# One core, cross attention with a routed feed-forward block: the kernel rewritten with prepared layouts, a folded layer norm, and routing done tile by tile

### What is the reference?

```python
# x (2,1024,256); ctx (2,77,256); 8 experts of 256 rows each; float32
x = x + xattn(layernorm(x), ctx)          # relu projections W, softmax over 77, times ctx
h = layernorm(x)
y1 = ln(h + mha(h))                       # 4 heads; attention runs over the two batch entries
gates = softmax(y1 @ wg); idx = argmax(gates)          # top 1 of 8
loc = cumsum(onehot(idx)) position in its expert; keep = loc < 256
disp = rows of y1 put at slot idx*256 + loc
ye = (disp @ w1 + b1) @ w2 + b2           # no nonlinearity between w1 and w2
y2 = ln(y1 + where(keep, gate * ye[slot], 0))
out = x + y2
```

### Which lines change?

- The host hands over x token-major and feature-major, W, in_proj and out_proj transposed, w1 and w2 of an expert interleaved in one 2 MB block, and tables of constants; the transposes of these on the chip go.
- The first layer norm isn't applied: W is centred (`wc`), x goes to TensorE as it is, and the reciprocal deviation scales the scores.
- The query bias becomes 4 extra score columns, the value and output biases become one row `bo2`, the two-way softmax becomes a tanh.
- The router's logits are 8 extra columns of the value and output projections; y1 isn't transposed and has no matmul of its own.
- Each pair is routed in its own step (`choose`, `router_places`, `route`) and scattered in the step after next; the program is unrolled, with the w12 matmuls of one step set by a table.
- b12 is 8 matmuls of 32 columns each in four column positions and one addition. `zn` moves from VectorE to ScalarE.

More of the change, by code:

```diff
@@ L29, with block_kernel @@
 P = 128
+L, D, NJ, E, H, HD, S2, FT = 2, 256, 8, 8, 4, 64, 77, 8
+CAP = 256
+PW = L * D
+GC = D + E
+WIN = 3 * D + E + H
+DW = 2 * D + 2
+GATE, TOK = 2 * D, 2 * D + 1
+T = L * NJ
+NTOK = 4096
 EPS = 1e-5
 NEG = -10000.0
[L32 to L52, removed]
+C_ID, C_TOK, C_REV, C_SGN, C_PLACE, C_END = 0, 128, 144, 160, 176, 208
+K_DIAG, K_G1, K_BQ, K_WG, K_BV, K_BO, K_BE1, K_END = 0, 2, 4, 12, 28, 284, 540, 796
+R_BO, R_G1, R_BE1, R_G2, R_BE2 = range(5)
+UNITS = [(8, 8, 0)] + [(2, 6, 4)] * 7 + [(6, 8, 0), (8, 6, 0)]
+def block_kernel(nc, x_tok, x_fm, wx, ctx_fm, ctx_nat, mask, win, wnat, wo, cols, rows_in, b1p, w12in, b2, cst_in, out, xdisp):
     with ExitStack() as ctx:
@@ new lines, in block_kernel @@
+        disp = sb("disp", [P, T, DW])
+        disp_lj = disp[:, :, :].rearrange("p (l j) w -> p l j w", l=L)
+        disp_f = disp[:, :, :].rearrange("p t w -> p (t w)")
+        zero = disp[:, T - 2:T, :].rearrange("p t w -> p (t w)")
+        zo, zt = disp_f[:, 0:NJ * PW], disp_f[:, NJ * PW:2 * NJ * PW]
+        ring = sb("ring", [P, 2, 2, FT, D])
+        w12 = sb("w12", [P, E, 2, D])
+        b12p = sb("b12p", [P, E, D])
+        wx_sb, wc = sb("wx_sb", [P, 2, D]), sb("wc", [P, 2, D])
+        ctxT, ctx_sb = sb("ctxT", [P, 2, L * S2]), sb("ctx_sb", [S2, L, D])
@@ new lines, in block_kernel @@
+        x2n = sb("x2n", [P, 2, L * S2])
+        mask_i, nmask = sb("mask_i", [P, L * S2], I32), sb("nmask", [P, L, S2])
+        win_sb = sb("win_sb", [P, 2, WIN])
+        wo_sb = sb("wo_sb", [P, 2, GC])
+        rows = sb("rows", [P, 5, D])
+        bo2 = sb("bo2", [P, GC])
+        nbwg = sb("nbwg", [P, E])
+        g1wg = sb("g1wg", [P, 2, E])
+        cst = sb("cst", [P, C_END])
+        ident = cst[:, C_ID:C_ID + P]
+        tokc = cst[:, C_TOK:C_TOK + T]
+        revc = cst[:, C_REV:C_REV + 16].rearrange("p (l e) -> p l e", l=L)
@@ new lines, in block_kernel @@
+        xres = sb("xres", [P, 2, L, D])
+        h_sb = sb("h_sb", [P, 2, L, D])
+        hb = sb("hb", [P, 2, L, GC])
+        hT = sb("hT", [P, 2, L * P])
+        hd = sb("hd", [P, 2, P])
+        kvd = sb("kvd", [P, 2, D])
+        v1c = sb("v1c", [P, GC + E + H])
+        prod = sb("prod", [P, L, D])
+        dsc, s8, th, pr = [sb(n, [P, L, H]) for n in ("dsc", "s8", "th", "pr")]
+        o_sb = sb("o_sb", [P, L, D])
+        oT = sb("oT", [P, 2, L * P])
+        r_sb = sb("r_sb", [P, L, GC])
@@ L61, in bank @@
+        nl = sb("nl", [P, 2, L, E])
+        gmin, gsum, first = sb("gmin", [P, 2, L]), sb("gsum", [P, 2, L]), sb("first", [P, L])
+        gex = sb("gex", [P, L, E])
+        rank = sb("rank", [P, L, E])
+        hot = sb("hot", [P, 2, 2, L, E], BF16)
+        runs = sb("runs", [P, NJ + 1, 2, L, E], BF16)
+        pick = sb("pick", [P, 2, L, E])
+        loc = sb("loc", [P, 2, L])
+        over = sb("over", [P, L])
+        slot = sb("slot", [P, L, NJ], I32)
         def bank(name):
             return ctx.enter_context(nc.psum_tensor(name, [P, 512], F32))
-        x_sb = sb("x_sb", [P, NJ * PW])
@@ L117, in block_kernel @@
[L117 to L128, removed]
@@ L143, in block_kernel @@
[L143 to L152, removed]
@@ new lines, in block_kernel @@
+        s_wx, s_ctx, s_cst, s_k, s_wn, s_win, s_wo, s_rows, s_b1, s_b2, s_mask = [sem(n + "_loaded") for n in (
+            "wx", "ctx", "cst", "cols", "wnat", "win", "wo", "rows", "b1", "b2", "mask")]
+        s_xf = [sem(f"xf_loaded{i}") for i in range(3)]
+        s_xt = [sem(f"xt_loaded{i}") for i in range(3)]
+        s_w = [sem("w_loaded0"), sem("w_loaded1")]
+        s_c256, s_const, s_tri, s_zero, s_eps, s_zb = [sem(n) for n in (
+            "c256_ready", "const_ready", "tri_ready", "zero_ready", "eps_ready", "b12_zeroed")]
@@ L202, in block_kernel @@
+        s_st = {n: sem(f"stats_{n}_ready") for n in "xhybz"}
         s_var = {n: sem(f"var_{n}_ready") for n in "xhybz"}
@@ new lines, in store_base @@
+            def store_base(j):
+                sp.wait_ge(s_based, j + 1)
+                sp.dma_start(out_t[:, :, j], x_sb[:, j]).then_inc(s_bst, 16)
+            load_w(2)
+            load_w(3)
+            store_base(0)
+            load_w(4)
+            store_base(1)
+            load_w(5)
+            store_base(2)
+            load_w(6)
+            store_base(3)
+            store_base(4)
+            load_w(7)
+            store_base(5)
+            store_base(6)
+            sp.wait_ge(s_scat, 16 * T)
@@ new lines, in scatter @@
+            def scatter(j):
+                pool.wait_ge(s_slot, j + 1)
+                if j:
+                    pool.wait_ge(s_scat, 16 * L * j)
+                for l in range(L):
+                    pool.indirect_dma_start(out=xdisp, out_offset=bass.IndirectOffsetOnAxis(ap=slot[:, l, j:j + 1], axis=0),
+                                            in_=disp[:, l * NJ + j, :], in_offset=None,
+                                            bounds_check=E * CAP - 1, oob_is_err=False).then_inc(s_scat, 16)
@@ new lines, in _ @@
+            pool.memset(zero, 0.0).then_inc(s_zero, 1)
+            for k in range(NJ + 3):
+                if 3 <= k:
+                    if k == 3:
+                        pool.wait_ge(s_zd, 16 * E)
+                        pool.wait_ge(s_cst, 16)
+                        pool.tensor_copy(disp[:, :, TOK], tokc).then_inc(s_tok, 1)
+                        pool.wait_ge(s_tok, 1)
+                    scatter(k - 3)
+                if k == NJ + 2:
+                    break
+                if k + 1 < NJ:
+                    rstd("x", k + 1)
+                if 0 <= k - 1 < NJ:
+                    if k == 1:
+                        pool.wait_ge(s_rows, 16)
+                        pool.wait_ge(s_bo2, 2)
+                    biased_h(k - 1)
+                if 0 <= k - 2:
+                    rstd("y", k - 2)
+                if 0 <= k - 1 < NJ:
+                    gate_parts(k - 1)
+                if k < NJ:
+                    rstd("h", k)
+                if 0 <= k - 2:
+                    rstd("b", k - 2)
+                    minus_mean(k - 2)
+                if k < NJ:
+                    if k == 0:
+                        pool.wait_ge(s_rows, 16)
+                    kept_rows(k)
+                if 0 <= k - 2:
+                    without_expert(k - 2)
+                    run_counts(k - 2)
@@ new lines, in kvd_copy, with tanh, gates @@
+            def kvd_copy(j):
+                act.wait_ge(s_kp, j + 1)
+                if j:
+                    act.wait_ge(s_o, j)
+                copy(kvd[:, :, :].rearrange("p k d -> p (k d)"), KV[:, :], s_kvd)
+            def tanh(j):
+                act.wait_ge(s_s, j + 1)
+                act.activation(th[:, :, :], s8[:, :, :], ACT.Tanh, scale=0.5 * HD ** -0.5).then_inc(s_th, 1)
+            def gates(j):
+                act.wait_ge(s_gmin, j + 1)
+                for l in range(L):
+                    last = act.activation(gex[:, l, :], nl[:, j % 2, l, :], ACT.Exp, scale=-1.0, bias=gmin[:, j % 2, l:l + 1],
+                                          accum_out=gsum[:, j % 2, l:l + 1])
+                last.then_inc(s_gex, 1)
@@ new lines, in base_norm, with w12_copy @@
+            def base_norm(j):
+                act.wait_ge(s_nmb, j + 1)
+                if j:
+                    act.wait_ge(s_zw, j)
+                for l in range(L):
+                    last = act.activation(zn[:, l, :], disp[:, l * NJ + j, 0:D], ACT.Identity, scale=rs["b"][:, j % 2, l:l + 1], bias=nmb[:, l:l + 1])
+                last.then_inc(s_zn, 1)
+            def w12_copy(e):
+                act.wait_ge(s_w12p, e + 1)
+                copy(w12[:, e].rearrange("p c d -> p (c d)"), AC[:, :], s_w12)
@@ L555, in z_norm @@
                 last.then_inc(s_zh, 1)
+            copied, units = 0, 0
+            for k in range(NJ + 2):
+                if 0 <= k - 2:
+                    oT_copy(k - 2)
+                if k < NJ:
+                    x1_relu(k)
+                if 0 <= k - 1 < NJ:
+                    hT_copy(k - 1)
+                if k < NJ:
+                    scores_exp(k)
+                units += UNITS[k][0]
+                if copied < units // 16:
+                    w12_copy(copied)
+                    copied += 1
+                if 0 <= k - 1 < NJ:
+                    v1_copy(k - 1)
+                    kvd_copy(k - 1)
+                if k < NJ:
+                    probsT_copy(k)
+                units += UNITS[k][1]
+                if copied < units // 16:
+                    w12_copy(copied)
+                    copied += 1
+                if 0 <= k - 1 < NJ:
+                    tanh(k - 1)
+                if 0 <= k - 2:
+                    gates(k - 2)
+                    base_norm(k - 2)
+                units += UNITS[k][2]
+                if copied < units // 16:
+                    w12_copy(copied)
+                    copied += 1
             for e in range(E + 3):
@@ L567, in _, with stats @@
```

(239 more changed lines are left out.)

1151 lines of the change are left out of this document (333 added, 818 removed).

### Where does the old version spend its time?

One profiled execution on the slowest core, in us unless ns is written; L12 is line 12 of the kernel. 1 busy time (PEld: TensorE's weight loads), 2 busy tenths in 40 slices (PEclk: granted clock), 3 DMA queues, 4 the chain that ended last, 5 costly groups with the idle time before them and its releaser, 6 DMA issues.

```text
span 267.5 us, 3776 instructions
## 1 busy us (share of the span) xinstructions
PE 217.9 (81%) x1110; PEld 167.9 (63%) x1110; DVE 198.6 (74%) x602; ACT 83.4 (31%) x179; POOL 121.6 (45%) x186
## 2 busy tenths in 40 slices
PE   2699999999979998997999799975988776997000
PEld 2687677787669676766967686863666434875000
DVE  0734979799699979969987999999686920788740
ACT  3046214334233333423333242340213002354310
POOL 3712224125514422551442254254488682268874
PEclk9999999999999999999999999999799598899655
DMA  5999987100280064018006402800343249801111
GB/s 154 386 311 382 392 320 262 60 0 1 58 299 0 0 200 153 0 54 299 0 0 211 143 0 59 294 0 2 111 166 146 81 123 312 308 21 61 53 41 57
DMA packets 23080, 36.92 MB, mean 138 GB/s; under 512 B 1761, under 2 KB 16929, under 8 KB 23066
## 3 DMA queue, kind: packets, MB, share of 16 engines
q1 hardware_dynamic: 20754, 31.63, 34.7%
q0 software_dynamic: 2128, 4.95, 5.2%
q10 hardware_dynamic: 185, 0.19, 0.3%
HBM read 25.60 MB, written 12.62 MB: 143 GB/s over the span
## 4 chain that ended last, share of the span: by engine, by line
DVE 34%; PE 22%; POOL 18%; issue 16%; DMA 6%; POOLq 1%; DVEq 1%; SPq 1%; ACT 0%
PE w12acc L975 5%; POOL slot_rows L330 4%; POOL out_x L409 4%; DVE dm L649 3%; DVE b12p L722 3%; DMA slots<-slot_rows 3%; PE tpB L1043 3%; POOL zw L337 2%; DVE xres L610 2%; PE psKV L1010 2%; DVE pr L659 2%; DMA slot_rows<-disp,slot 2%; DMA x_sb<-in_x 2%; DVE xn L583 2%; DVE stats_h L571 2%
## 5 line engine op out<-in xcount | busy, mean ns | idle before, releaser
L975 PE MATMUL w12acc<-slots,w1T 128*128 128x256 f32 x256 | 65.0, 389 | 1.3 <-DVE slot L844 1.3
L975 PEld LDWEIGHTS w12acc<-slots,w1T 128*128 128x128 f32 x256 | 45.9, 192 | 7.0 <-issue 1.8
L330 POOL DMA_INDIRECT slot_rows<-disp,slot x16 | 16.8, 1048 | 9.6 <-DVE slot L844 4.3
L583 DVE TENSOR_SCALAR xn<-x_sb,mv_x,rstd_x 128x256 f32<-128x256 f32 (+1 forms) x16 | 8.7, 587 | 13.9 <-POOL rstd_x L310 13.9
L409 POOL DMA_INDIRECT out_x<-disp,toki x16 | 16.5, 1031 | 4.2 <-issue 4.2
L308 POOL TENSOR_TENSOR vareps_y<-mv_y,epst 128x2 f32<-128x2 f32 x8 | 1.8, 228 | 36.0 <-DVE mv_y L577 35.9
L337 POOL TENSOR_TENSOR zw<-zn,row_g 128x512 f32<-128x512 f32 x8 | 11.2, 1394 | 15.3 <-DVE zn L583 15.3
L722 DVE SCALAR_TENSOR_TENSOR b12p<-slots,b1T,b12p 128x256 f32<-128x256 f32 (+1 forms) x32 | 17.4, 543 | 0.0
L1043 PE MATMUL tpB<-xnT,wT 128*128 128x256 f32 x64 | 16.8, 410 | 0.0
L1010 PE MATMUL psKV<-winT,hdT 128*128 128x512 f32 x32 | 16.5, 640 | 0.2 <-DVE hdT L627 0.2
L308 POOL TENSOR_TENSOR vareps_h<-mv_h,epst 128x2 f32<-128x2 f32 x8 | 4.0, 506 | 27.4 <-DVE mv_h L577 27.4
(11 more groups left out here) (201 smaller groups left out, 529.5 us busy)
## 6 DMA issues: line engine op xcount, KB each, us to landing
slots<-in_L_ffn_w SPq DMA_DIRECT2D x16, 1024.0 KB, 7.7
slot_rows<-disp SPq DMA_DIRECT2D x8, 514.0 KB, 9.0
slots<-slot_rows SPq DMA_DIRECT2D x7, 514.0 KB, 7.7
out_x<-x_sb SPq DMA_DIRECT2D x8, 256.0 KB, 2.2
x_sb<-in_x SPq DMA_DIRECT2D x2, 768.0 KB, 9.8
raw<-in_L_ffn_in_proj_w SPq DMA_DIRECT2D x1, 768.0 KB, 7.1
x_sb<-in_x SPq DMA_DIRECT2D x4, 128.0 KB, 4.5
slots<-slot_rows SPq DMA_DIRECT2D x1, 258.0 KB, 3.0
```

The costliest lines, as they stand in the source:

```text
L330: pool.indirect_dma_start(out=xdisp, out_offset=bass.IndirectOffsetOnAxis(ap=slot[:, l, j:j + 1], axis=0), in_=disp[:, l * NJ + j, :], in_ ...
L583: return dve.tensor_scalar(dst, src, mv[n][:, l, 0:1], rs[n][:, l:l + 1], ALU.subtract, ALU.mult)
L975: last = pe.matmul(AC[:, c * D:(c + 1) * D], w1T[:, t, c * P:(c + 1) * P], w2_sb[:, par, t, :], start=(t == 0), stop=(t == FT - 1))
```

### How long did it take before?

| | |
|---|---|
| median of 3 runs | 269.54 us (268.19 to 270.95) |
| span of the profiled execution | 267.5 us |
| TensorE matmul busy | 217.9 us (81%) |
| VectorE busy | 198.6 us (74%) |
| GpSimd busy | 121.6 us (45%) |
| ScalarE busy | 83.4 us (31%) |
| chain that ended last, by engine | VectorE 34%, TensorE 22%, GpSimd 18%, issue 16%, DMA 6% |
| mean granted TensorE clock | 0.941 |

### What was expected?

TensorE and VectorE were taken to share the loop's limit, so both had to shrink. 269.5 - 28 (loop) - 8 (after the loop) + 4 (new waits) gave about 238 us, between 226 and 254.

### What happened to the run time?

The kernel now needs 7.3% more time.

The new kernel takes 287.32 us (286.99 to 289.75, 4 runs) against 268.87 us beside it: ratio 1.073, interval 1.067 to 1.080. It is slower by some 19 us, where 238 us was forecast.

A forecast was written before the change was run, and what follows sets the result against it.

The forecast's parts named there:

- the sum: Whole kernel: 269.5 less 28 for the loop and 8 after it, plus 4 for new waits, about 238 us.
- VectorE at 16 to 17 us, TensorE at 17 to 18 us a step: Loop: busy time per step falls from 20.3 us on VectorE and 21.6 on TensorE, if four column positions overlap.
- A step takes about 19 us with a microsecond of coupling: Loop: each step 4.4 us shorter than 23.3; six or seven full steps give 28 us.
- a ring of waits: Loop: waits from attended through residual, rstd and h transposes outlast the work; 25 us steps, about 275 us; slower: chance 0.06.
- The setup is even: Before the loop: transposes go, constant products come in; counted as no change.
- After the loop about 32 us in place of 42: Last step to first slot load: two short steps, one routing, two scatters and moved weight products remain; 8 us taken off.
- The experts, forecast to stay: After the slot load: the experts' 42.5 us stay as they were.

The follow-up runs named there:

- the fastest kernel here: Against the new kernel: zn later, mix and h earlier, loads reordered, step 0's w12 products behind the first pair's attended rows, W centred before x's statistics; 257.21 us, ratio 0.956.

### Why was the prediction wrong?

**The main cause.** The new kernel was 19 us slower than the one before because one operation off the path, the normed rows `zn` for tokens without an expert, was moved from VectorE to ScalarE and put in front of the next step's oT copy, which takes the transposed attention output out of PSUM. There it waits for VectorE's statistics of y1 and two operations of GpSimd, and holds up the copy on which TensorE's h transposes and projection depend: TensorE waited 13.1 us in all for it. With `zn`, still on ScalarE, moved behind the next exponentials, and GpSimd's two operations that read it moved along, these waits went and the ratio to the kernel before fell from 1.073 to 0.992 (267.85 us): all of the loss. The two halves of that move were not run apart; GpSimd's part shows on the chain that ended last only at the last scatter, which started 2.9 us after its slots were known and 1.0 us with the move. The Trainium skill, page "PSUM — Partial Sum Buffer", section "Engine vs sequencer instructions", says of the queues of ScalarE, VectorE and GpSimd that they are strict FIFO; the trace agrees, with a finished operand that waited 3.6 us (121.2 to 124.85) behind work that has nothing to do with it.

`zn` explains that the kernel became slower, and not all that the forecast missed. By the stamps of the traces the new kernel falls short of the forecast by 20 us in five loop steps (2.1 won, 22 forecast), 15 in the drain (7.1 lost, 8 won in the sum) and 13 before the third pair's residual, counted as even. With `zn` moved it is still 30 us over 238, and the fastest kernel here took 257.21.

**"VectorE at 16 to 17 us, TensorE at 17 to 18 us a step": right, VectorE a little lower.** With `zn` late and o_sb early, so that neither wait is left, a step of 19.7 us holds 15.7 us of VectorE and 17.6 of TensorE. The b12 sums in four column positions overlap: a run of 16 matmul instructions takes 1.07 us, where 16 of the same length with 128 columns take 3.62. The Trainium skill, page "TensorE: Matmul & The Clock Gate", section "Why this matters for your kernels", gives 2.38 times for three such tiles (M=32, N=512); here four, with N=256, gave 3.4 (3.62 / 1.07).

**"A step takes about 19 us with a microsecond of coupling": the step that failed.** It took 22.6 us. The coupling was 4 to 5 us and not one: from 117 to 140 us TensorE stood 2.04 us for o_sb, the attention output that VectorE mixes, and 2.30 us for the oT copy. The prediction had named a ring of waits as the way to the other side, through attended, residual, rstd, h transposes and the choosing and mixing on VectorE, and priced it at 275 us, with a chance of 0.06 for slower; but it looked for the ring on VectorE and GpSimd and did not follow ScalarE's order, where `zn` was put down as work taken off VectorE. The measured step is shorter than the 25 us of that way and the time longer than its 275, since the start and the drain lost too. Two runs tell the links apart. With the mix moved ahead of the residual and `zn` left where it was the kernel took 292.65 us, slower, with the wait for the oT copy at 19.2 us; with `zn` and mix both moved it took 263.52 us, with steps of 19.9 us. So the late o_sb counts only once `zn` is out of the way, and is then worth about 4 us (ratio 0.976 against 0.992; the intervals allow 1 to 8).

**What the stops cost in clock.** In the loop of the kernel before the granted clock was 1.00 throughout. In the new one TensorE stops at the head of each step, and in some steps what follows runs in part at the lower of its two levels (1.2 and 2.4 GHz): in the step from 117 us, after stops of 2.04 and 2.30 us, the projection took 2.76 us and the scores 1.53, at a clock of 0.63 and 0.58, where they take 1.78 and 0.85 at full clock. The last projection, after a wait of 3.5 us for the oT copy, took 3.86 us at 0.50. But not each stop is followed by that: the step from 73 us, with stops of 2.04 and 1.87 us, kept 1.00, and took 21.8 us all the same. Of the five steps three take 21.8 us, two of them at 1.00 and one at 0.92; the other two, at 0.93 and 0.85, take about 2 us more. So the clock goes with some 4 us of the five steps at most, and at 1.00 the waits alone hold a step at 21.8.

**"The setup is even": wrong by 13 us.** The residual of the third pair came at 72.3 us, not 59.1. 3.5 us of that is work done ahead, 36 of the w12 products for 28 (an expert has 16, of two matmul instructions each). The rest was not counted: TensorE waited 5.9 us for the context's layouts, VectorE for the second pair of x to 20.6 us, behind a 2 MB block, and the constant products ran with VectorE's copies in between. Sorting the loads gave back 1.8% (ratio 1.055 from 1.073); moving the first expert's products behind the first pair brought the first residual from 35.5 to 26.3 us and the end by 0.4%, within the error. So the order of the loads explains about 5 us, with the uncertainty of two ratios. Why the clock was 0.85 and 0.77 in the first 38 us of that last kernel (0.91 and 0.90 in the first 53 of the new one), and how much the constant products cost by themselves, was not separated.

**"After the loop about 32 us in place of 42": wrong, in part in the same way.** (Of these 10 us the prediction's sum took 8.) From the residual of the eighth pair to TensorE's first slot rows it took 53.6 us against 46.5, the largest loss after the setup. Two waits for the oT copy, of 3.6 and 3.5 us, the 28 matmul instructions left for the last step and a projection at the lower clock (3.86 us) lie in it, and the last scatter stands behind the operations on `zn` on GpSimd. With `zn` late this stretch fell to 45.4 us, with the mix early as well to 42.3: still not 10 under the kernel before, and what holds the rest was not tested. The experts, forecast to stay, did: 46.2 us for 46.7, counted from the first slot rows.

### What carries over to other kernels?

When work moves to an idle engine, check what stands behind it in that engine's queue, and not how busy the engine is: ScalarE was busy for 22% of the span and yet held TensorE. Put operations whose result nobody needs soon behind those that the busiest engine waits for, even if their inputs come first. Price a pipeline by the longest ring that crosses the engines' orders, and only then by busy time; where a trace shows TensorE's clock falling after a stop, add what that cost (here at most 2 us in two of five steps).

### What was not expected of the hardware?

Removing one of two waits of a ring made it longer (292.65 us from 287.32): the order on VectorE that brought o_sb early put y1's statistics, and so `zn` and the oT copy, later. Two stops of TensorE of about 2 us in one step were followed by a clock of 1.00 in one step and of 0.63 in another. In four column positions matmuls of 32 columns ran 3.4 times as dense as full ones. In the first 38 us of the run with the reordered setup, with TensorE idle for 8.4 us of the first 23, the clock was 0.85 and then 0.77, and the first expert's 32 matmul instructions (its 16 products) took 8.97 us; at full clock 12 of them take 2.76.
